# Layer 1's matmuls and products at every fourth place of a step, three blocks ahead

**Profile.** One profiled execution on the slowest core, in us unless ns is written; L12 is line 12 of the kernel. 1 busy time (PEld: TensorE's weight loads), 2 busy tenths in 40 slices (PEclk: granted clock), 3 DMA queues, 4 the chain that ended last, 5 costly groups with the idle time before them and its releaser, 6 DMA issues.

```text
span 1876.5 us, 32807 instructions
## 1 busy us (share of the span) xinstructions
PE 1763.3 (94%) x7080; PEld 1298.4 (69%) x7080; DVE 1572.8 (84%) x4741; ACT 1379.1 (73%) x4502; POOL 1317.3 (70%) x1036
## 2 busy tenths in 40 slices
PE   0399999999999999999999999999999999999998
PEld 0277777777777777777767777777777777777763
DVE  1259898988998899889979889888998898888884
ACT  1387777877787788777868778877887777778750
POOL 7678777877777687777767778777777765566530
PEclk9999999999999999999999999999999999999999
DMA  3566666666566566665656656665666666656440
GB/s 99 150 136 142 143 152 127 144 148 143 126 148 147 119 149 151 147 125 136 151 114 143 151 119 148 150 147 117 148 150 145 130 141 149 136 131 147 81 76 0
DMA packets 131701, 248.76 MB, mean 133 GB/s; under 512 B 24129, under 2 KB 53057, under 8 KB 131426
## 3 DMA queue, kind: packets, MB, share of 16 engines
q0 software_dynamic: 45056, 138.44, 41.1%
q1 hardware_dynamic: 86498, 109.02, 18.3%
HBM read 100.57 MB, written 12.59 MB: 60 GB/s over the span
## 4 chain that ended last, share of the span: by engine, by line
PE 85%; DVE 7%; issue 3%; POOL 2%; ACT 1%; DMA 1%; DVEq 0%; SPq 0%; ACTq 0%
PE bank L588 30%; PE bank L590 26%; PE bank L589 26%; DVE chain L480 4%; POOL rows L234 2%; PE bank L607 1%; DVE run L514 1%; PE bank L659 1%; DVE pair_z L430 1%; ACT work L347 1%; PE bank L651 0%; PE bank L649 0%; PE bank L650 0%; DVE run L540 0%; POOL pair_lo L246 0%
## 5 line engine op out<-in xcount | busy, mean ns | idle before, releaser
L347 ACT ACTIVATE work<-bank,x_rows 128x128 f32<-128x128 f32 x4096 | 1170.1, 381 | 358.4 <-PE bank L590 346.9
L480 DVE SCALAR_TENSOR_TENSOR chain<-bank,x_rows,chain 128x128 f32<-128x128 f32 x3072 | 855.3, 342 | 90.2 <-PE bank L590 81.4
L588 PE MATMUL bank<-w_h,cur_h 128*128 128x512 f32 x2048 | 851.3, 416 | 33.6 <-DVE chain L480 28.6
L589 PE MATMUL bank<-w_h,cur_l 128*128 128x512 f32 x2048 | 804.8, 393 | 0.0
L590 PE MATMUL bank<-w_l,cur_h 128*128 128x512 f32 x2048 | 804.3, 393 | 0.0
L588 PEld LDWEIGHTS bank<-w_h,cur_h 128*128 128x128 f32 x2048 | 386.3, 189 | 268.7 <-DVE chain L480 173.8
L260 POOL TENSOR_TENSOR scaled_sum<-work 128x512 f32<-128x512 f32 x256 | 336.4, 1314 | 172.6 <-ACT work L347 159.0
L590 PEld LDWEIGHTS bank<-w_l,cur_h 128*128 128x128 f32 x2048 | 386.9, 189 | 85.3
L589 PEld LDWEIGHTS bank<-w_h,cur_l 128*128 128x128 f32 x2048 | 387.6, 189 | 64.1
L480 DVE SCALAR_TENSOR_TENSOR chain<-bank,x_rows,scaled_sum 128x128 f32<-128x128 f32 x1024 | 286.1, 341 | 116.0 <-PE bank L590 109.8
L246 POOL TENSOR_TENSOR pair_lo<-pair_z,pair_hi 128x1024 fp32r<-128x1024 f32 x128 | 307.0, 2399 | 84.5 <-ACT pair_hi L326 52.2
(11 more groups left out here) (53 smaller groups left out, 610.7 us busy)
## 6 DMA issues: line engine op xcount, KB each, us to landing
work<-work POOLq DMA_DIRECT2D x256, 512.0 KB, 4.8
rot<-turned SPq DMA_DIRECT2D x256, 256.0 KB, 4.9
base<-turned SPq DMA_DIRECT2D x64, 256.0 KB, 4.7
turned<-columns SPq DMA_DIRECT2D x256, 32.0 KB
last_hl<-turned SPq DMA_DIRECT2D x128, 64.0 KB, 4.2
rows<-tbl,ids_now POOLq DMA_INDIRECT x256, 3.9
turned<-columns SPq DMA_DIRECT2D x256, 16.0 KB
work<-w SPq DMA_DIRECT2D x1, 2048.0 KB, 10.2
```

Of the source, the lines that this page charges most:

```text
L347: mul = act.activation(scaled[:, d, g, N * j:N * j + N], bank[:, U_SCALED + g % 2, N * j:N * j + N], ACT.Copy, scale=x_rows[:, r % 8, f, d ...
L480: dve.scalar_tensor_tensor(chain[:, d, j, :], bank[:, U_CHAINED + g % 2, N * j:N * j + N], x_rows[:, slot % 8, GROUP * (GROUPS + g) + j, d ...
L588: pe.matmul(acc, wh, hi, start=start, stop=False)
L589: pe.matmul(acc, wl, hi, start=False, stop=False)
```

**Old kernel.**

- median of 3 runs: 1877.26 us (1877.18 to 1879.72)
- the profiled execution's own time: 1878.35 us
- its span: 1876.5 us
- busy: PE, PEld: 1763.3 us (94%), 1298.4 us (69%)
- busy: DVE, ACT, POOL: 1572.8 us (84%), 1379.1 us (73%), 1317.3 us (70%)
- granted TensorE clock, mean of the span: 0.992
- chain that ended last: PE 85%, DVE 7%, issue 3%, POOL 2%, ACT 1%, DMA 1%

**Reference program.**

```python
e = jnp.stack([tbl_0[ids[:, 0]], ..., tbl_31[ids[:, 31]]], axis=1)      # 1024 x 32 fields x 32
x0 = prev = e
for W in (filter_0, filter_1):                                          # 1024 -> 128, 4096 -> 128
    z = jnp.einsum('bhd,bmd->bhmd', x0, prev).reshape(b, h * m, d)
    cur = relu(jnp.einsum('bpd,pn->bnd', z, W[0]))
    prev = cur
    outs.append(cur)
z = sum(concatenate(outs, axis=1), axis=-1)                             # 1024 x 256
h = concatenate([z, dense_ctx], axis=1)
h = maximum(h @ W_top1 + b_top1, 0); h = maximum(h @ W_top2 + b_top2, 0)
y = h @ W_top3
```

**Modification.** The products of layer 1 move from places 3, 4, 6, 7, two blocks ahead, to 2, 6, 10, 14, three blocks ahead. The matmuls of layer 1 move from places 12, 13, 14, 15, 15 to 2, 6, 10, 14, 14. The split into high and low parts, the halving, the join, the sum and the fold move by a place or more. The gathered rows are turned five blocks ahead in place of four. ACC1 and BASE have two banks each. A product now waits for the low part of the block before it (`pair_lo_ready`), and the high part for layer 1's matmuls (`pair_used`). The first step is -5 in place of -4, and SyncE issues the load of `base` ahead of that of `last_hl`.

```diff
-PE_AT = {"pairs_2": (12, 13, 14, 15, 15)}
-ACT_AT = {"cur_1": 1, "cur_high_1": 2, "pair_high_2": (6, 9), "fifth_high_4": 7, "rows_4": 12, "base_3": 14}
-DVE_AT = {"halve": (8, 2), "join": 5, "sum": 11, "multiply_2": (3, 4, 6, 7), "fifth_4": 6,
-          "fifth_low_4": 10, "turn_4": 13, "fold": 15}
-POOL_AT = {"sum": 0, "cur_low_1": 3, "pair_low_2": (7, 10), "cur_sum_1": 14, "gather": (2, 6, 10, 13)}
+PE_AT = {"pairs_2": (2, 6, 10, 14, 14)}
+ACT_AT = {"cur_1": 1, "cur_high_1": 2, "pair_high": ((3, 8), (2, 0)), "fifth_high_5": 7, "base_4": 10, "rows_5": 12}
+DVE_AT = {"multiply_3": (2, 6, 10, 14), "halve": (9, 4), "fifth_5": 3, "join": 7, "fifth_low_5": 11, "sum": 12,
+          "turn_5": 15, "fold": 8}
+POOL_AT = {"sum": 0, "cur_low_1": 5, "pair_low": ((3, 10), (2, 1)), "cur_sum_1": 14, "gather": (2, 6, 9, 13)}
...
-        U_SCALED, U_CHAINED, ACC1, BASE, FEATURES = 0, 2, 4, 5, 6
+        U_SCALED, U_CHAINED, ACC1, BASE, FEATURES = 0, 2, 4, 6, 4
...
-            for i in range(-4, first):
+            for i in range(-5, first):
...
+                wait_count(sp, base_ready, k)
+                sp.dma_start(base[:], rows_from(k % 4, 0, 0, 4, COLS)).then_inc(base_in, 16)
                 wait_count(sp, pair_used, 3 * (k - 1))
...
-                wait_count(sp, base_ready, k)
-                sp.dma_start(base[:], rows_from(k % 4, 0, 0, 4, COLS)).then_inc(base_in, 16)
...
-            def pair_high(i, inner, g):
-
-                if has(i, inner, 2):
-                    act.wait_ge(paired, 4 * (i + 2) + 2 * g + 2)
+            def pair_high(i, inner, g, ahead):
+
+                if has(i, inner, ahead):
+                    act.wait_ge(paired, 4 * (i + ahead) + 2 * g + 2)
+                    wait_count(act, pair_used, 3 * (i + ahead - 1) + g + 1)
...
-                    if q == ACT_AT["base_3"] and has(i, inner, 3):
-                        act.wait_ge(base_in, 16 * (i + 4))
+                    if q == ACT_AT["base_4"] and has(i, inner, 4):
+                        act.wait_ge(base_in, 16 * (i + 5))
                         wait_count(act, paired, 4 * (i + 3))
-                        act.activation(bank[:, BASE, :], base[:], ACT.Copy).then_inc(base_ready, 1)
+                        act.activation(bank[:, BASE + (r + 4) % 2, :], base[:], ACT.Copy).then_inc(base_ready, 1)
...
-                    wait_count(dve, pair_used, 3 * (i + ahead - 1) + a // 2 + 1)
-                    dve.tensor_tensor(pair_z[:, a, :], rot[:, (r + ahead) % 2, a, :], bank[:, BASE, :], ALU.mult).then_inc(paired, 1)
+                    wait_count(dve, pair_lo_ready[a // 2], i + ahead)
+                    dve.tensor_tensor(pair_z[:, a, :], rot[:, (r + ahead) % 2, a, :], bank[:, BASE + (r + ahead) % 2, :],
+                                      ALU.mult).then_inc(paired, 1)
...
-                k, g, acc = i + 2, a // 2, bank[:, ACC1, :]
+                k, g, acc = i + 2, a // 2, bank[:, ACC1 + slot % 2, :]
                 if a == 0:
-                    wait_count(pe, cur_hi_ready, k)
+                    wait_count(pe, cur_hi_ready, k - 1)
```

More of the change, by code:

```diff
@@ L240, in _, with pair_low @@
                 gather(f, 0)
-            def pair_low(i, inner, g):
-                if has(i, inner, 2):
-                    pool.wait_ge(pair_hi_ready, 2 * (i + 2) + g + 1)
+            def pair_low(i, inner, g, ahead):
+                if has(i, inner, ahead):
+                    pool.wait_ge(pair_hi_ready, 2 * (i + ahead) + g + 1)
                     pool.tensor_tensor(pair_lo[:, 2 * g:2 * g + 2, :], pair_z[:, 2 * g:2 * g + 2, :],
@@ L263, in step @@
             def step(i, r, inner):
-                tile_ahead = (r + 12) // PER_TILE
-                parity, group = tile_ahead % 2, (r + 4) % PER_TILE
+                tile_ahead = (r + 13) // PER_TILE
+                parity, group = tile_ahead % 2, (r + 5) % PER_TILE
                 fetch = inner or tile_ahead < TILES
@@ L286, in step @@
                     for g in range(2):
-                        if q == POOL_AT["pair_low_2"][g]:
-                            pair_low(i, inner, g)
+                        if q == POOL_AT["pair_low"][g][1]:
+                            pair_low(i, inner, g, POOL_AT["pair_low"][g][0])
                     if q == POOL_AT["cur_low_1"] and has(i, inner, 1):
@@ L320, in _ @@
                                ).then_inc(w2_hi, 1)
-            def pair_high(i, inner, g):
-                if has(i, inner, 2):
-                    act.wait_ge(paired, 4 * (i + 2) + 2 * g + 2)
+            def pair_high(i, inner, g, ahead):
+                if has(i, inner, ahead):
+                    act.wait_ge(paired, 4 * (i + ahead) + 2 * g + 2)
+                    wait_count(act, pair_used, 3 * (i + ahead - 1) + g + 1)
                     act.activation(pair_hi[:, 2 * g:2 * g + 2, :], pair_z[:, 2 * g:2 * g + 2, :],
                                    ACT.Copy).then_inc(pair_hi_ready, 1)
-            by_column = bank[:, ACC1, :].rearrange("p (q d b) -> p q d b", q=4, d=DQ)
+            by_column = [bank[:, ACC1 + n, :].rearrange("p (q d b) -> p q d b", q=4, d=DQ) for n in range(2)]
             def scale_group(i, r, inner, q):
@@ L351, in step @@
             def step(i, r, inner):
-                k4, tile4 = r + 4, (r + 4) // PER_TILE
-                d0 = DQ * (k4 % PER_TILE)
+                k5, tile5 = r + 5, (r + 5) // PER_TILE
                 for q in range(QUARTERS):
                     scale_group(i, r, inner, q)
-                    if q == ACT_AT["base_3"] and has(i, inner, 3):
-                        act.wait_ge(base_in, 16 * (i + 4))
+                    if q == ACT_AT["base_4"] and has(i, inner, 4):
+                        act.wait_ge(base_in, 16 * (i + 5))
@@ L358, in step @@
                         wait_count(act, paired, 4 * (i + 3))
-                        act.activation(bank[:, BASE, :], base[:], ACT.Copy).then_inc(base_ready, 1)
-                    if q == ACT_AT["fifth_high_4"] and has(i, inner, 4) and k4 % PER_TILE == 0:
-                        t = (i - r) // PER_TILE + tile4 if inner else tile4
+                        act.activation(bank[:, BASE + (r + 4) % 2, :], base[:], ACT.Copy).then_inc(base_ready, 1)
+                    if q == ACT_AT["fifth_high_5"] and has(i, inner, 5) and k5 % PER_TILE == 0:
+                        t = (i - r) // PER_TILE + tile5 if inner else tile5
@@ L362, in step @@
                         act.wait_ge(fifth_made, t + 1)
-                        act.activation(rows[:, tile4 % 2, F:F + HALF_F, :].bitcast(F32R), fifth[:], ACT.Copy
+                        act.activation(rows[:, tile5 % 2, F:F + HALF_F, :].bitcast(F32R), fifth[:], ACT.Copy
                                        ).then_inc(fifth_hi, 1)
[L365 to L369, removed]
+                    if q == ACT_AT["rows_5"] and has(i, inner, 5):
+                        d0 = DQ * (k5 % PER_TILE)
+                        act.wait_ge(gathered[tile5 % 2], (i - r) * F + 16 * F * (tile5 // 2 + 1) if inner
+                                    else 16 * F * (tile5 // 2 + 1))
+                        wait_count(act, chained, 4 * GROUPS * DQ * (i - 2))
+                        act.activation(x_rows[:, k5 % 8, :, :], rows[:, tile5 % 2, 0:F, d0:d0 + DQ],
@@ L375, in step @@
                         wait_count(act, cur_lo_ready, i)
-                        act.activation(cur[:, 1 - r % 2, :].rearrange("p (d q b) -> p q d b", d=DQ, q=4), by_column,
+                        act.activation(cur[:, 1 - r % 2, :].rearrange("p (d q b) -> p q d b", d=DQ, q=4),
+                                       by_column[(r + 1) % 2],
                                        ACT.Relu).then_inc(cur_ready, 1)
                     if q == ACT_AT["cur_high_1"] and has(i, inner, 1):
-                        act.activation(cur_h[:, (r + 1) % 4].rearrange("p d (q b) -> p q d b", q=4), by_column,
+                        act.activation(cur_h[:, (r + 1) % 4].rearrange("p d (q b) -> p q d b", q=4),
+                                       by_column[(r + 1) % 2],
                                        ACT.Relu).then_inc(cur_hi_ready, 1)
[L381 to L384, removed]
+                    for g in range(2):
+                        ahead, place = ACT_AT["pair_high"][g]
+                        if q == place:
+                            pair_high(i, inner, g, ahead)
             run_steps(act, step, 16, 16, 48)
@@ L432, in fifth_product @@
             def fifth_product(i, r, inner):
[L434 to L439, removed]
+                if has(i, inner, 5) and (r + 5) % PER_TILE == 0:
+                    tile5 = (r + 5) // PER_TILE
+                    dve.wait_ge(gathered[tile5 % 2], (i - r) * F + 16 * F * (tile5 // 2 + 1) if inner
+                                else 16 * F * (tile5 // 2 + 1))
+                    wait_count(dve, fifth_lo, tiles_before(i, r, inner, 5))
+                    dve.tensor_tensor(fifth[:], rows[:, tile5 % 2, 0:HALF_F, :], rows[:, tile5 % 2, HALF_F:F, :],
@@ L440, in fifth_product @@
```

(24 more changed lines are left out.)

**After the run.** Change in run time: +6.2%.

| | before | after |
|---|---|---|
| median | 1877.76 us | 1995.29 us (1992.04 to 1995.93, 4 runs) |
| ratio, 95% interval | 1 | 1.062 (1.0602 to 1.0639) |
| span of the profiled execution | 1876.5 us | 1988.4 us |
| granted TensorE clock, mean | 0.992 | 0.979 |
| VectorE busy | 1572.8 us | 1703.4 us |

What follows compares the result with a forecast made beforehand. TensorE bounds the middle of the kernel, slowed by stalls for banks VectorE hasn't emptied. 1877 - 68 (fewer stalls) + 6 (start) = 1815 us, with 1780 to 1860 us holding it 8 times in 10.

Steps and rivals of the forecast that it cites:

- an extra VectorE operation at 0.59 us: VectorE at a place shared with a product: 0.59 us on top of 1.04 us for four chain operations, so 1.63 us.
- the layer-2 sum: VectorE's 2.1 us sum at place 11 loses another 1.1 us before; at place 12 after, it still costs 0.75 us.
- 0.4 us a block for the folds: Folds come every eighth block; 0.4 us for them is part of the 1.5 us of stalls remaining after the change.
- TensorE was held by VectorE: Middle of the kernel: blocks take 27.3 us, not 24.7; the missing 2.6 us are waits for banks VectorE hasn't emptied.
- 1.1 us off each block: Stalls per block fall from 2.6 to 1.5 us, as products sit where TensorE's nine matmuls take 2.04 us against VectorE's 1.63.
- The 68 us: Saving over the middle of the kernel: 1.1 us a block over about 62 blocks.
- The start: Step 0: TensorE wants block 2's layer-1 operands ten places sooner, estimated at 6 us lost.
- The strongest rival: Late pair_hi across the step boundary: TensorE waits at place 10, 1.5 us a block beyond the saving, about 1900 us; slower 0.08.

**Why the prediction was wrong: two places of VectorE that it didn't check.**

The main cause of the measured outcome, 1995.29 us against 1877.76, is not the spread of layer 1 that the change is named after but two small moves on VectorE that came with it. They cost 128 us together, and without them the same change takes 1867.16 us (median of runs from 1850.5 to 1885.3).

- **The halving of the chains, from places 8 and 2 to 9 and 4, cost 59 us.** There it meets GpSimd's subtractions for the low parts (pair_lo and cur_l). Both instructions of the pair read two SBUF operands; VectorE's ends 0.56 us after GpSimd's, and takes 2.2 us in place of 0.7. With the halvings alone put back, the kernel took 1936.1 us. In the kernel before, one halving moved from 8 to 9, with nothing else changed, cost 84 us (1962.2 us). The prediction charged an extra VectorE operation at 0.59 us wherever it stood, and had no term for the move of the halvings. That is the step of it that failed: the duration in the trace belonged to the place as well as to the operation. Its own rows held the hint. It priced the layer-2 sum, a 128x512 operation like the others, at 2.1 us without asking why; the sum met GpSimd's own sum of scaled groups (scaled_sum), and takes 0.68 us where it meets nothing.
- **Layer 1's fold, from place 15 to 8, cost 69 us.** It waits for a sum that GpSimd makes at place 14 of the same step. Eight times VectorE stood still, 65.3 us in all, 8.2 us a time, with TensorE behind it. With the fold alone put back the kernel took 1926.7 us; the kernel before with only its fold moved to 8 took 1964.7 us, 88 us more. The prediction charged 0.4 us a block for the folds and put their wait at nothing; the fold's move cost 1.1 us a block. This was legible in the diff and the code without any trace.
- **TensorE was held by VectorE, and products beside layer 1's matmuls let VectorE catch up: right in kind.** The prediction wanted 1.1 us off each block, by letting each product share a place with nine matmuls. With both moves undone, 25 of 62 blocks take about 25.6 us, where 45 of 62 took about 26.6 before. That the two typical blocks lie about as far apart as forecast is luck in part: the forecast was of the mean over all blocks, and the mean fell by 0.3 us.
- **The 68 us that this was to bring came to about 10 us net.** The mean over 62 blocks of that run is 26.8 us against 27.1 before, 0.3 us less. The trace shows what the spread runs into: the join of the halves meets scaled_sum in every block (0.66 us more of VectorE), the halving at 8 waits out pair_lo in five blocks of 28.2 to 30.8 us and in the last ones (27.0 us each), and the first block of each tile has products and copies of its own. Which of these takes how much of the missing 58 us was not tried, and stays open.
- **The start: the size came out, the cause is another.** TensorE was to lose about 6 us by wanting block 2's layer-1 operands sooner. The last matmul of that block starts at 113.4 us in place of 107.6. But its first one, at 96.70 us, waits for nothing. Ahead of it TensorE waits 5.5 us for ScalarE to empty a bank of layer 2, and ScalarE had stood still for the load of `base`, which the change copies a block further ahead. This is read from the trace and was not tried. TensorE's and ScalarE's timelines of the kernel after have:

```profile
95.26 0.79 PE L592 MATMUL bank<-w_h,cur_h 128*128 128x512 f32 x1 [5.46 <-ACT work L348]
```

```profile
93.35 0.60 ACT L359 ACTIVATE bank<-base 128x512 f32<-128x512 f32 x1 [7.02 <-DMA base<-turned]
```

- **The strongest rival, named for the slower side, was the wrong one.** It had TensorE wait 1.5 us a block beyond the saving for a late hand-off of pair_hi and pair_lo. In the run with both moves undone, which keeps that hand-off, TensorE waits 77.4 us for pair_lo, 68.3 of them once at the start (74.8 and 68.7 before), and the kernel isn't slower.

The two losses add up (59.2 + 68.6 = 127.8 us singly, 128.1 together; the near equality is luck, as the last time is known to about 5 us). So the 118 us by which the kernel got slower are 128 us lost by the two moves and about 10 us gained by the rest of the change.

The spread of 35 us in ten runs of the kernel with both moves undone (1850.5 to 1885.3 us; the kernel before stays within 5 us) would fit a halving that starts within a microsecond of pair_lo and is now ahead of it, now behind, as it is from block to block in the one trace there is: mostly 0.68 us, but 3.69 us in five blocks where it also began 0.7 us ahead. The granted clock, 0.987 to 0.996 over these runs, is the other candidate. Which of them makes the spread is not shown.

**What to carry to other kernels.**

When a change moves a VectorE operation with two SBUF inputs, look up what GpSimd does at the new place; a mean in the trace holds only for the company the operation had, and a large difference between operations of one size (0.7 and 2.1 us here) says that one of them may be held. For each moved operation read its waits, and ask at which place of the step the other engine makes what it waits for: a wait for a later place of the same step stalls every engine that the mover feeds. The moves made only to make room deserve the same arithmetic as the move the change is about.

**What the runs showed of the hardware.**

VectorE and GpSimd took turns for whole instructions. A VectorE operation on two SBUF inputs that came second ended 0.56 us after GpSimd's tensor operation, 0.68 us being its whole length alone, whether GpSimd's took 1.3, 1.6 or 2.4 us. The hold is recorded as busy time of VectorE, so it looks like a slow instruction and not like a wait. The record's start doesn't tell who was first: the halving at 900.93 us lost against a cur_l recorded from 901.16 us. In the kernel before, the 41 halvings (400 to 1600 us) that met a cur_l alone, all recorded 0.14 to 0.44 us ahead of it, took 0.68 us, and cur_l ended 1.16 us after them.

An idle TensorE paid twice. Stretches of the kernel after, around one fold (the columns are the stretch, its length, the busy us of PE, PEld, DVE, ACT and POOL, the granted clock, the DMA share and GB/s):

```profile
945.00:966.00 21.00, 20.26 (x85) 15.35 (x84) 18.68 (x55) 16.25 (x54) 15.40 (x13) 1.00 0.66 151
970.00:979.00 9.00, 3.57 (x8) 2.81 (x9) 5.38 (x17) 0.61 (x3) 2.59 (x3) 0.50 0.32 60
980.00:984.00 4.00, 4.00 (x17) 2.87 (x17) 3.80 (x14) 2.28 (x8) 0.00 (x0) 1.00 0.00 0
984.00:1010.00 26.00, 25.05 (x107) 19.34 (x106) 24.13 (x70) 20.97 (x70) 20.22 (x16) 1.00 0.63 142
```

The granted clock was at 1.00 while TensorE was busy, fell while it stood idle for 8.7 us, and was at 0.50 from 970 to 979 us; behind the pause the matmuls started 0.43 us apart, the lower of the two levels (1.2 GHz), before they came back to 0.23 us (2.4 GHz). TensorE's timeline:

```profile
975.43 0.79 PE L592 MATMUL bank<-w_h,cur_h 128*128 128x512 f32 x1 [8.73 <-DVE chain L484]
...
979.83 0.39 PE L593 MATMUL bank<-w_h,cur_l 128*128 128x512 f32 x1
```

From the first of these starts to the second are ten matmuls in 4.4 us, where 0.227 us apiece makes 2.3: 2.1 us lost on top of the pause. In the kernel before with its fold moved to place 8, TensorE paused 73 us in front of the eight folds and lost 17 us to the low clock behind them, 90 us; the kernel lost 88. The same sum for the kernel after, 66 and 16 us, gives 82 us, of which putting the fold back returned 69; where the other 13 us went is open.
